# Scattering per-edge sums beside the node stage of a graph layer, from a DRAM spill, instead of inside the edge stage

## The chip, the cores and the metric

One core of a Trainium2 chip. The metric is device microseconds for one execution of the kernel; times are medians of the runs shown. The engines are named as the profile names them: PE (matrix products and transposes), DVE (vector), ACT (scalar functions), POOL (GpSimd, which here issues gathers and scatters and does some vector work), SP (issues the plain loads and stores).

## What is computed

One layer of a graph network over 100000 nodes of 128 features, with 50000 edges of 64 attributes, sorted by destination (`dst`). Destinations are denser at low node numbers: they are drawn as 100000 times the square of a uniform number.

```python
deg = max(zeros(n).at[dst].add(1.0), 1.0)
edge_weight = (deg[src] * deg[dst]) ** (-0.5)
edge_msg = relu(edge_attr @ W1e + b1e) @ W2e + b2e
agg = segment_sum((x[src] + edge_msg) * edge_weight[:, None], dst, n)
h = relu(((1 + gin_eps) * x + agg) @ W1n + b1n) @ W2n + b2n
out = h + x
out = out * rsqrt(mean(out * out) + RMS_EPS) * rms_w
result = layernorm(x + out)
```

## The kernel before

Four stretches follow each other. **Counting and lists**: the degree of every node is counted with one-hot matmuls (98 batches of 4 tiles of 128 edges), then DVE works out, for every edge, whether it continues the run of its predecessor (`cont`), the length of its run, the row to scatter to (`sca_i`), and the joins of runs that cross partitions (`same`, `fin_i`). Partition p holds 391 consecutive edges, so tile t is the t-th edge of every partition. Meanwhile SP fills the accumulator in DRAM (`agg_scratch`) with zeros, and POOL begins to gather rows `x[src]`, one indirect DMA of 128 rows per tile, into `xs`, a ring of 40 batches.

**Edges**: 98 batches. PE picks the source degrees (16 matmuls a batch, `pick_counts`), transposes the attributes and does the two matrix products; DVE masks (`pick_column`), reads out degrees (`degree`), adds the gathered rows (`messages`, which waits on `xs_in`) and keeps a running sum along each partition's edges (`sum_tile`); ACT scales messages by `ds` and the sums by `dd` into `scaled`, a ring of SR = 4 batches. `scaled` waits for the scatters of the batch four earlier (semaphores `scattered`). POOL scatters each tile of `scaled` (`scatter`), rows that end a run only, and between scatters issues the gathers that are left (`gather`): its queue is one hand-written order. DVE writes its part without loops, PE and ACT use loops.

**The hand-over**: when all scatters have landed, the sums that are left at the ends of partitions are joined by one matmul and added to `agg_scratch` by one indirect DMA that adds (`fin_added`). Only then does SP load the first block of `agg_scratch` (`ag`).

**Nodes**: 49 blocks of 16 x 128 nodes, four steps each, 196 steps. Each step PE transposes `xn` and `ag` into one bank, does two products and adds a bias; ACT moves `cT` and `hn`, squares with accumulation and takes the root (`rms`); DVE adds `res`, multiplies by the weight into a bank, gathers statistics of `z`; POOL scales `xn` by `rms` into `xsc`, which DVE adds to make `z`, and makes three of four output tiles (`on`), ACT the fourth. SP loads `xn` and `ag` four blocks ahead and stores `on`. `run` unrolls 16 steps and loops over them; the number of steps an operation lags behind is written into each `node_step`.

Of the kernel before, what the change touches and what calls it, by code (L numbers as in the profile page):

```python
# [5 lines left out]
class Count:  # L25


    def __init__(self, i, per, base, first=1):
        self.i, self.per, self.base, self.first = i, per, base, first

    def __add__(self, k):
        return Count(self.i, self.per, self.base + k, self.first)

    def __sub__(self, k):
        return Count(self.i, self.per, self.base - k, self.first)

    def __mul__(self, k):
        return Count(self.i, self.per * k, self.base * k, self.first)

    def __floordiv__(self, k):  # L40
        assert self.per % k == 0
        return Count(self.i, self.per // k, self.base // k, self.first)
# [5 lines left out]
def build(nc, x, src, dst, edge_attr, W1n, b1n, W2n, b2n, W1e, b1e, W2e, b2e, gin_eps, rms_w, out):  # L48
# [7 lines left out]
    P = 128  # L56
# [9 lines left out]
    T = -(-E // P)  # L66
    BATCHES = -(-T // TB)
    BATCHES += BATCHES % 2
    CW = BATCHES * TB
    LAST_P = E - (P - 1) * T  # L70
    FIN_B, FIN_J = (T - 1) // TB, (T - 1) % TB
    assert 0 < LAST_P < T and FIN_B == BATCHES - 1 and FIN_J < TB - 1

    NO_NODE = 2 * N
    XS = 40
    SR = 4
    EB = 4
    DR = 4
    TEMPS = 8
    DRAIN = 7  # L80
    XN_FREE = 20
    ROWS = (P - 1) // 16 * 16
# [16 lines left out]
    BLOCKS = -(-(NPP + 1) // BN)  # L99
    LASTC = NPP - (BLOCKS - 1) * BN  # L100
    assert 0 < LASTC < BN
# [5 lines left out]
    SPLIT = BLOCKS - 4  # L107

    agg_d = nc.dram_tensor("agg_scratch", (N + P, D), f32)
    agg_rows = agg_d[:, :]  # L110
    high_d = nc.dram_tensor("src_high_scratch", (CW * P,), f16)

    with ExitStack() as ctx:
# [31 lines left out]
        bias = sb("bias", [P, 2, TB, D], bf16)  # L145

# [7 lines left out]
        src_x = sb("src_x", [P, CW], i32)  # L154
        dst_x = sb("dst_x", [P, T + 2], i32)
        sca_i = sb("sca_i", [P, T], i32)
        dst_hi = sb("dst_hi", [P, CW])
        dst_step = sb("dst_step", [P, CW])
        src_lo = sb("src_lo", [P, CW])
        cont = sb("cont", [P, T])  # L160
        dd = sb("dd", [P, T])
        src_hi = sb("src_hi", [P, CW])
        high_b = sb("high_b", [BATCHES, W], f16)
        zeros = sb("zeros", [P, BN, D])
        digits = sb("digits", [P, HCH, 2, LOW], f16)
        ea = sb("ea", [P, 2, EB * TB, ED])
        highq = sb("highq", [P, 2, EB * W], f16)
        picks = sb("picks", [P, 2, HCH, W], f16)
        deg = sb("deg", [P, DR, TB])
        ds = sb("ds", [P, 2, TB])  # L170


        temps = [xs[:, XS - TEMPS + k, :, :].rearrange("p j d -> p (j d)")[:, 0:T] for k in range(TEMPS)]
        gidx, far, sca_f, eqn, new, fst, start, left = temps

        gidx_i = sb("gidx_i", [P, T], i32)
        dst_f = sb("dst_f", [P, T + 2])
        length = sb("length", [P, T])
        rows_b = sb("rows_b", [P, 3, P])
        low_m = sb("low_m", [P, P])  # L180
        up_m = sb("up_m", [P, P])
        same = sb("same", [P, P])
        apart3 = sb("apart3", [P, 3, P])
        edge3 = sb("edge3", [P, 3])
        fin_no_i = sb("fin_no_i", [P, 1], i32)
        fin_no = sb("fin_no", [P, 1])
        fin_len = sb("fin_len", [P, 1])
        fin_dd = sb("fin_dd", [P, 1])
        flag = sb("flag", [P, 2])
        away = sb("away", [P, 1])  # L190
        fin_f = sb("fin_f", [P, 1])
        fin_i = sb("fin_i", [P, 1], i32)


        counting = early.enter_context(ExitStack())

        def sb(name, shape, dt=f32):
            return counting.enter_context(nc.sbuf_tensor(name, shape, dt))

        hi_i = sb("hi_i", [P, T], i32)  # L200
        lo_i = sb("lo_i", [P, T], i32)
        src_hi_i = sb("src_hi_i", [P, CW], i32)
        src_lo_i = sb("src_lo_i", [P, CW], i32)
        oh_hi = sb("oh_hi", [P, 2, TB, HIGH], f16)
        steps = sb("steps", [P, 2, TB, P], f16)
        counting.close()
# [10 lines left out]
        summing.close()  # L217

        def sb(name, shape, dt=f32):
            return early.enter_context(nc.sbuf_tensor(name, shape, dt))  # L220

        picked = sb("picked", [P, TB, 2, LOW], f16)
# [4 lines left out]
        sums = sb("sums", [P, 2, TB, D])  # L227
        scaled = sb("scaled", [P, SR, TB, D])

# [4 lines left out]

        res = sb("res", [P, RR, TB, D])
        on = sb("on", [P, OR, BN, D])
        xn = sb("xn", [P, XR, BN, D])
# [3 lines left out]
        ag = sb("ag", [P, AR, BN, D])  # L241
        z = sb("z", [P, ZR, TB, D])
        squares = sb("squares", [P, 4, TB, D])
# [23 lines left out]
        before_in = sem("before_in")  # L267
# [24 lines left out]
        lengths_ready = sem("lengths_ready")  # L292
        dd_ready = sem("dd_ready")
        dd_scaled = sem("dd_scaled")
        lists_ready = sem("lists_ready")

        ea_in = sems("ea_in", 2)
        xs_in = sems("xs_in", XS)
        highq_in = sems("highq_in", 2)
# [6 lines left out]
        deg_ready = sem("deg_ready")  # L306
        ds_ready = sem("ds_ready")
# [8 lines left out]
        scaled_ready = sem("scaled_ready")  # L316
        scattered = sems("scattered", SR)
        fin_summed = sem("fin_summed")
        fin_scaled = sem("fin_scaled")
        fin_added = sem("fin_added")  # L320
# [52 lines left out]
        def run(eng, total, unroll, step, tail=0, head=1, peel=0, begin=0):  # L373


            rounds = total // unroll - peel
            for n in range(begin, head * unroll):
                step(n, n % unroll)
            with eng.Fori(head, rounds) as i:
                for u in range(unroll):  # L380
                    step(Count(i, unroll, u, head), u)
            for n in range(rounds * unroll, total + tail):
                step(n, n % unroll)

# [33 lines left out]
        ZERO_DMAS = BLOCKS + 2  # L418
        EA_TAIL = BATCHES - LAST_P // (EB * TB) * EB

        WEIGHTS = 8
        COUNTS = (0, 1, 6, 7)

        def ea_rows(b):

            return max(0, min(EB * TB, LAST_P - b * EB * TB))

        def ea_dmas(b):

            return 1 if ea_rows(b) == EB * TB else 3 if ea_rows(b) else 2  # L430

        def ea_loaded(b):

            if isinstance(b, Count):
                return (b // (2 * EB) + 1) * 16
            return 16 * sum(ea_dmas(k) for k in range(b // EB % 2, b // EB + 1, 2))

        def plain(b):

            return min(TB, T - 1 - b * TB)  # L440

        x_main = x[0:NPP * P, :].rearrange("(p i) d -> p i d", p=P)
        ag_main = agg_d[0:NPP * P, :].rearrange("(p i) d -> p i d", p=P)
        out_main = out[0:NPP * P, :].rearrange("(p i) d -> p i d", p=P)

        def store_step(eng, B, o, k):

            c, w = k * TB, min(TB, LASTC - k * TB)
            eng.wait_ge(fin_dve, SPB + k + 1)
            eng.wait_ge(fin_last, B * SPB + min(k + 1, SPB - 1))  # L450
            eng.dma_start(out_main[:, B * BN + c:B * BN + c + w, :], on[:, o, c:c + w, :]).then_inc(out_sent[o], 16)

        @block.sync
        def _(sp):
            sp.dma_start(src_x[:, 0:LAST_P], bass.AP(src.tensor, 0, [[T, P], [1, LAST_P]])).then_inc(src_first, 16)
            sp.wait_ge(src_padded, 1)
            sp.dma_start(src_x[0:ROWS, LAST_P:T], bass.AP(src.tensor, LAST_P, [[T, ROWS], [1, T - LAST_P]])
                         ).then_inc(src_rest, 16)
            sp.dma_start(src_x[ROWS:P - 1, LAST_P:T],
                         bass.AP(src.tensor, ROWS * T + LAST_P, [[T, P - 1 - ROWS], [1, T - LAST_P]])).then_inc(src_rest, 16)  # L460

            sp.wait_ge(zero_set, 1)

            def zero(first, last):
                for k in range(first, min(last, BLOCKS)):
                    c, w = k * BN, min(BN, NPP - k * BN)
                    need(sp, agg_zeroed[k % ZERO_AHEAD], 16 * (k // ZERO_AHEAD))
                    sp.dma_start(ag_main[:, c:c + w, :], zeros[:, 0:w, :]).then_inc(agg_zeroed[k % ZERO_AHEAD], 16)
# [8 lines left out]
            for lo, hi in ((1, 1 + ROWS), (1 + ROWS, P)):  # L477
                sp.dma_start(dst_x[lo:hi, 0:1], bass.AP(dst.tensor, lo * T - 1, [[T, hi - lo], [1, 1]]),
                             allow_slow_non_contiguous=True).then_inc(before_in, 16)
# [9 lines left out]
            def row_loads(b):  # L489
                n = min(EB, BATCHES - b * EB) * W  # L490
                need(sp, picks_ready, (b - 1) * EB)
                sp.dma_start(highq[:, b % 2, 0:n],
                             high_d[b * EB * W:b * EB * W + n].rearrange("(o c) -> o c", o=1).partition_broadcast(P)
                             ).then_inc(highq_in[b % 2], 16)

            def edge_loads(b):
                s, first, w, v = b % 2, b * EB * TB, min(EB * TB, T - b * EB * TB), ea_rows(b)

                def rows(lo, hi, n):
                    sp.dma_start(ea[lo:hi, s, 0:n, :].rearrange("p t d -> p (t d)"),  # L500
# [763 lines left out]
```

## Time and profile before

| | us |
|---|---|
| median of 3 runs | 1623.23 (1623.19 to 1623.78) |
| span of the profiled execution | 1621.4 |
| PE busy | 1376.2 (85%) |
| POOL busy | 1309.6 (81%) |
| DVE busy | 1294.2 (80%) |
| ACT busy | 1050.1 (65%) |

The profiled execution's span runs from its first to its last instruction. Busy time of an engine is summed over the whole span, so an engine can be full in one stretch and idle in another; the stretches have to be read apart. PE's granted clock is given as a share of 2.4 GHz, and 0.50 is its lower level. "Idle before" tells how long an engine stood just before a group of instructions, and who ended that. An indirect DMA's time on POOL is that of writing it out; when its data lands stands elsewhere.

### The profile page before, as it was taken

How to read it: one execution, taken by the hardware profiler on the slowest of the kernel's cores; microseconds unless marked ns; L12 is line 12 of the kernel's file. 1: busy time of each engine (PE TensorE's matmuls, PEld its weight loads, DVE VectorE, ACT ScalarE, POOL GpSimd, SP SyncE). 2: the span in 40 equal slices, each digit the busy share in tenths (PEclk: the TensorE clock that was granted, in tenths of full speed). 3: DMA queues.
4: the chain of work that ended last, by engine and by line, in shares of the span. 5: the costliest groups of instructions: out<-in, count | busy, mean ns of one | idle time of the engine just before them, and what ended most of it. 6: DMA issues, size and time to landing. Idle time of an engine off the chain costs nothing. (4 is left out here: it accounts for less than half of the span.)

```text
span 1621.4 us, 33827 instructions
## 1 busy us (share of the span) xinstructions
PE 1376.2 (85%) x7563; PEld 865.4 (53%) x7563; DVE 1294.2 (80%) x4160; ACT 1050.1 (65%) x3889; POOL 1309.6 (81%) x2146
## 2 busy tenths in 40 slices
PE   7995899888878888887878781499999999999993
PEld 4553455444434344443434340377777777777772
DVE  8999798767766766676666672099999999999998
ACT  7995254444444344344344342299999999999997
POOL 7777777777777777777777777369999999999997
PEclk9998899988999898899988895699999999999997
DMA  9999332222222222222222411436777777677763
GB/s 345 378 376 387 117 97 68 68 79 80 67 67 67 69 88 70 67 67 67 80 80 68 157 42 40 145 131 245 291 264 289 264 279 277 267 291 267 290 254 152
DMA packets 63860, 275.61 MB, mean 170 GB/s; under 512 B 17737, under 2 KB 20211, under 8 KB 39344
## 3 DMA queue, kind: packets, MB, share of 16 engines
q1 hardware_dynamic: 38066, 230.80, 38.1%
q0 software_dynamic: 25136, 43.60, 9.2%
q10 hardware_dynamic: 590, 0.53, 0.1%
q14 instruction: 53, 0.43, 0.1%
q8 instruction: 15, 0.25, 0.1%
HBM read 154.37 MB, written 128.19 MB: 174 GB/s over the span
## 5 line engine op out<-in xcount | busy, mean ns | idle before, releaser
L600 POOL DMA_INDIRECT xs<-in_x,src_x x391 | 393.5, 1006 | 119.3 <-issue 104.8
L607 POOL DMA_INDIRECT agg_scratch<-scaled,sca_i x390 | 392.8, 1007 | 118.8 <-issue 106.3
L1157 PE MATMUL bank<-digits,picks 128*128 128x512 f16 x1568 | 414.4, 412 | 0.0
L731 ACT ACTIVATE scaled<-sums,dd 128x128 f32<-128x128 f32 x390 | 124.5, 390 | 442.8 <-DMA agg_scratch<-scaled,sca_i 442.8
L641 POOL TENSOR_SCALAR xsc<-xn,rms 128x128 f32<-128x128 f32 x784 | 277.5, 371 | 61.9 <-issue 18.1
L963 DVE SCALAR_TENSOR_TENSOR sums<-sums,cont,weights 128x128 f32<-128x128 f32 x391 | 135.1, 345 | 235.8 <-issue 218.2
L943 DVE SCALAR_TENSOR_TENSOR picked<-iota_h,src_lo,bank 128x512 f16<-128x512 f16 x392 | 288.6, 737 | 9.1 <-PE bank L1157 8.2
L779 ACT ACTIVATE squares<-res 128x128 f32<-128x128 f32 x784 | 257.6, 437 | 0.0
L1157 PEld LDWEIGHTS bank<-digits,picks 128*128 128x128 f16 x1568 | 165.0, 105 | 172.5 <-issue 49.9
L655 POOL TENSOR_SCALAR on<-z,neg_mean,rstd 128x128 f32<-128x128 f32 x564 | 244.3, 443 | 0.0
L1214 PEld LDWEIGHTS bank<-w2n,hn 128*128 128x128 f32 x1568 | 205.8, 191 | 70.5 <-issue 64.6
L1175 PE MATMUL bank<-eaT,w1e 64*128 64x512 f32 x196 | 123.3, 712 | 128.3 <-ACT eaT L703 128.2
L779 ACT ACTIVATION_READ_ACCUMULATOR squares<-res 128x1 f32 x784 | 224.8, 330 | 0.0
L1214 PE MATMUL bank<-w2n,hn 128*128 128x128 f32 x1568 | 206.7, 275 | 0.4 <-ACT hn L766 0.4
L1237 PE MATMUL bank<-cT,w1n 128*128 128x512 f32 x392 | 201.6, 596 | 0.2 <-ACT cT L761 0.2
L1051 DVE TENSOR_TENSOR res<-bank,xn 128x512 f32<-128x512 f32 x196 | 133.0, 679 | 50.3 <-PE bank L1214 49.1
L1077 DVE BATCH_NORM_STATS2 stats<-z 128x6 f32<-128x128 f32 x784 | 168.7, 274 | 0.0
L766 ACT ACTIVATE hn<-bank,b1n_c 128x512 f32<-128x512 f32 x196 | 158.9, 811 | 4.0 <-PE bank L1237 4.0
L861 DVE TENSOR_SCALAR picks<-highq,high_no 128x512 f16<-128x512 f16 x392 | 151.1, 387 | 10.4 <-PE bank L1157 10.3
L761 ACT ACTIVATE cT<-bank 128x512 f32<-128x512 f32 x196 | 139.5, 712 | 27.8 <-PE bank L1230 27.8
L1230 PE MATMUL bank<-ident,ag 128*128 128x128 f32 x784 | 118.6, 274 | 31.1 <-DMA ag<-agg_scratch 31.1
L836 DVE TENSOR_SCALAR oh_hi<-iota_h,dst_hi 128x782 f16<-128x782 f16 x392 | 131.4, 421 | 3.3 <-PE bank L1135 3.3
(153 smaller groups left out, 2336.1 us busy)
## 6 DMA issues: line engine op xcount, KB each, us to landing
agg_scratch<-zeros SPq DMA_DIRECT2D x48, 1024.0 KB
xn<-in_x SPq DMA_DIRECT2D x48, 1024.0 KB, 8.8
out<-on SPq DMA_DIRECT2D x48, 1024.0 KB, 4.9
ag<-agg_scratch SPq DMA_DIRECT2D x47, 1024.0 KB, 6.8
highq<-src_high_scratch SPq DMA_DIRECT2D x24, 512.0 KB, 3.9
ea<-in_edge_attr SPq DMA_DIRECT2D x21, 512.0 KB, 3.7
xs<-in_x,src_x POOLq DMA_INDIRECT x391, 2.7
agg_scratch<-scaled,sca_i POOLq DMA_INDIRECT x390, 2.2
```

The source lines that it names most:

```text
L600: pool.indirect_dma_start(out=xs[:, b % XS, j, :], out_offset=None, in_=x, in_offset=bass.IndirectOffsetOnAxis(ap=src_x[:, t:t + 1], axis= ...
L607: pool.indirect_dma_start(out=agg_rows, out_offset=bass.IndirectOffsetOnAxis(ap=sca_i[:, t:t + 1], axis=0), in_=scaled[:, b % SR, j, :], i ...
L641: last = pool.tensor_scalar(xsc[:, s % 2, j, :], xn[:, xsl, h + j, :], rms[:, s, j:j + 1], 1.0, ALU.mult, ALU.mult)
L655: last = pool.tensor_scalar(on[:, o, h + j, :], z[:, v, j, :], neg_mean[:, v // SPB, h + j:h + j + 1], rstd[:, v // SPB, h + j:h + j + 1], ...
L766: act.activation(hn[:, s, :], ps[2 + s][:, :], ACT.Relu, bias=b1n_c[:, 0:1]).then_inc(hn_ready, 1)
L779: last = act.activation(squares[:, s, j, :], res[:, s, j, :], ACT.Square, accum_out=ssq[:, v // SPB, s * TB + j:s * TB + j + 1])
L861: return dve.tensor_scalar(picks[:, b % 2, c, :], highq[:, b // EB % 2, b % EB * W:(b % EB + 1) * W], high_no[:, c:c + 1], None, ALU.is_equal)
L943: return dve.scalar_tensor_tensor(picked[:, j, :, :], iota_h[:, 0:LOW].unsqueeze(1).to_broadcast([P, 2, LOW]), src_lo[:, b * TB + j:b * TB ...
L1077: last = dve.bn_stats(stats[:, (v // SPB) % 2, (v % SPB) * TB + j, :], z[:, v, j, :])
L1157: last = pe.matmul(ps[COUNTS[tile]][:, :], picks[:, s, c, tile * P:(tile + 1) * P], digits[:, c, :, :].rearrange("p d l -> p (d l)"), star ...
L1214: last = pe.matmul(ps[4 + s][:, j * P:(j + 1) * P], hn[:, s, j * P:(j + 1) * P], w2n[:, :], start=False, stop=j == TB - 1)
L1237: pe.matmul(ps[2 + s][:, :], w1n[:, :], cT[:, s, :], start=True, stop=True).then_inc(hn_done, 1)
```

## The change

Edges are now dealt out in G = 7 groups of 7168, 56 tiles each (T = 392): group 0 holds the last edges, that is the highest nodes, group 6 the first. Node blocks are 2048 consecutive nodes, and the highest come first.

- **Spill.** Run sums are no longer scaled after summing: run lengths are known ahead, and `floor_degrees` multiplies them into the degrees, so that `ds` carries them. SP writes the sums of each pair of batches to `sums_scratch` in DRAM (`spill`). ACT's `scaled` is gone.
- **POOL's order.** All 392 gathers come first (`xs` is a ring of 34 batches), then 28 chunks of 14 tiles are loaded back into `staged` (three slots) by direct DMAs on POOL's own queue (`reload`), and each tile is scattered from there. Seven joins, one per group, each with an adding DMA (`join`), which raises `group_done`. After the last join POOL goes on to node work.
- **Joins.** One matmul per group between edge batches on PE (`join_tails`), copied by ACT into `joined`.
- **Nodes by group.** SP reads, for each block, how many groups it needs (`wait_for_groups`, with counts worked out in the list stage) and waits for them before it loads `ag`.
- **Alone.** For steps 0 to 47 (`solo`, ALONE = 48) DVE and ACT do POOL's share: DVE multiplies `xn` by `rms` and adds in one operation per tile, and makes one `on` of four; ACT makes three. From step 48 POOL has its old share.
- Lists per group: `dst` and `src` are loaded in nine pieces, `left` is filled by six doubling steps, 21 transposes instead of 3. Edge loads are per pair of batches with four slots. The edge parts of PE and ACT, and SP's node part, are written out without loops.

```diff
@@ sizes @@
+    G = 7
+    T = -(-E // (P * G * 2 * TB)) * G * 2 * TB
+    TG = T // G
-    XS = 40
-    SR = 4
+    XS = 34
+    SUMP = 4
+    SPILL_LAG = 7
+    CHUNK = 14
+    STAGES = 3
+    ALONE = 48
@@ SP @@
+            def spill(q):
+                sp.wait_ge(summed, (q + 1) * 2 * TB)
+                need(sp, spilled[q % 2], 16 * (q // 2))
+                sp.dma_start(spill_d[:, q * 2 * TB:(q + 1) * 2 * TB, :], sums[:, q % SUMP, :, :]).then_inc(spilled[q % 2], 16)
...
+            for q in range(ER, PAIRS):
+                edge_loads(q)
+                row_loads(q)
+                if q >= SPILL_LAG:
+                    spill(q - SPILL_LAG)
...
-            sp.wait_ge(fin_added, 16)
+            def wait_for_groups(B):
+                groups = sp.value_load(thr_i[0:1, B:B + 1], min_val=16, max_val=16 * G)
+                sp.wait_ge(group_done, groups)
+
+            wait_for_groups(0)
@@ POOL @@
+                if j == 0 and b >= XS:
                     pool.wait_ge(msg_ready, b - XS + 1)
...
+            def reload(k):
...
+                if k >= STAGES:
+                    pool.wait_ge(scattered[k % STAGES], chunk_scatters(k - STAGES))
+                pool.dma_start(staged[:, k % STAGES, :, :], spill_d[:, k * CHUNK:(k + 1) * CHUNK, :]
+                               ).then_inc(reloaded[k % STAGES], 16)
             def scatter(t):
-                pool.wait_ge(scaled_ready, t + 1)
+                k, j = t // CHUNK, t % CHUNK
+                if j == 0:
+                    pool.wait_ge(reloaded[k % STAGES], 16 * (k // STAGES + 1))
+                if j == CHUNK // 2:
+                    reload(k + STAGES - 1)
+                if t % TG == TG - 1:
+                    return
...
-            for t in range(T - 1):
-                scatter(t)
-                for g in range(t * (T - ahead) // beside, (t + 1) * (T - ahead) // beside):
-                    if ahead + g < T:
-                        gather(ahead + g)
+            for t in range(XS * TB, T):
+                gather(t)
+            for k in range(STAGES - 1):
+                reload(k)
+            for t in range(T):
+                scatter_on(t)
+            join(G - 1)
+            pool.wait_ge(group_done, 16 * G)
...
-                if live(m, STEPS):
+                if live(m, STEPS) and not solo(m):
...
-            run(pool, STEPS, SPB * XR, node_step, tail=15, head=3)
+            run_nodes(pool, node_step, 15, ALONE)
@@ ACT @@
-                    for j in range(plain(m) if isinstance(m, int) else TB):
-                        t = m * TB + j
-                        act.wait_ge(summed, at(t + 1))
-                        act.activation(scaled[:, q, j, :], sums[:, r, j, :], ACT.Copy, scale=dd[:, bass.ds(at(t), 1)]
-                                       ).then_inc(scaled_ready, 1)
...
+                    share = 3 if solo(m) else 1 if not isinstance(B, int) or B < SPLIT else 2 if B < BLOCKS - 2 else 1 if B < BLOCKS - 1 else 2 if m < STEPS - 1 else 0
@@ DVE, node steps @@
+                if live(m, STEPS) and solo(m):
...
+                    for j in range(TB):
+                        last = dve.scalar_tensor_tensor(z[:, v, j, :], xn[:, xsl, h + j, :], rms[:, v % 4, j:j + 1],
+                                                        ps[7][:, j * D:(j + 1) * D], ALU.mult, ALU.add)
+                    last.then_inc(z_ready, 1)
+                if live(m, STEPS) and not solo(m):
+                    dve.wait_ge(xsc_ready, at(m + 1 - ALONE))
```

## Rows read from the trace of the kernel before

**Rows 1.** Costliest groups of the page: busy, mean ns, idle before, releaser
```profile
L600 POOL DMA_INDIRECT xs<-in_x,src_x x391 | 393.5, 1006 | 119.3 <-issue 104.8
L607 POOL DMA_INDIRECT agg_scratch<-scaled,sca_i x390 | 392.8, 1007 | 118.8 <-issue 106.3
...
L731 ACT ACTIVATE scaled<-sums,dd 128x128 f32<-128x128 f32 x390 | 124.5, 390 | 442.8 <-DMA agg_scratch<-scaled,sca_i 442.8
...
L963 DVE SCALAR_TENSOR_TENSOR sums<-sums,cont,weights 128x128 f32<-128x128 f32 x391 | 135.1, 345 | 235.8 <-issue 218.2
```

**Rows 2.** Busy time by stretch: length, engines, PE clock, DMA share, GB/s
```profile
200.00:220.00 20.00, 20.00 (x105) 10.89 (x103) 18.55 (x62) 11.10 (x35) 15.12 (x17) 1.00 0.37 104
300.00:900.00 600.00, 493.50 (x2173) 248.04 (x2172) 408.78 (x1328) 251.60 (x770) 460.51 (x459) 0.90 0.24 71
980.00:1028.00 48.00, 1.65 (x6) 1.25 (x6) 7.30 (x19) 9.97 (x34) 36.73 (x38) 0.50 0.11 37
1100.00:1500.00 400.00, 400.00 (x2677) 315.97 (x2676) 397.78 (x1303) 400.00 (x1727) 379.67 (x987) 1.00 0.73 277
```
The engines in order: PE, PE's weight loads, DVE, ACT, POOL, each with its number of instructions.

**Rows 3.** `messages` on DVE: two of the timeline, and the line's summary
```profile
208.95 0.69 DVE L973 TENSOR_TENSOR msg<-bank,xs 128x512 f32<-128x512 f32 x1
...
245.98 0.68 DVE L973 TENSOR_TENSOR msg<-bank,xs 128x512 f32<-128x512 f32 x1
...
L973 DVE TENSOR_TENSOR msg<-bank,xs x98: 676/683/692, 189.9 to 993.6; 128x512 f32<-128x512 f32 x98
```

**Rows 4.** Timeline, a gather and the hand-over: start, duration, engine, idle before
```profile
207.22 0.94 POOL L600 DMA_INDIRECT xs<-in_x,src_x  x1 [0.30 <-issue]
...
1025.76 0.98 POOL L607 DMA_INDIRECT agg_scratch<-scaled,sca_i  x1 [0.30 <-issue]
...
1030.11 1.60 POOL L628 DMA_INDIRECT agg_scratch<-scaled,fin_i  x1 [2.08 <-issue]
...
1033.52 1.75 SPq L537 DMA_DIRECT2D ag<-agg_scratch  x4
...
1036.25 1.11 PE L1230 MATMUL bank<-ident,ag 128*128 128x128 f32 x4 [31.09 <-DMA ag<-agg_scratch]
```

**Rows 5.** Timeline of the node stage and its last outputs
```profile
1053.51 0.69 DVE L1100 TENSOR_TENSOR z<-bank,xsc 128x512 f32<-128x512 f32 x1
...
1190.55 0.68 DVE L1100 TENSOR_TENSOR z<-bank,xsc 128x512 f32<-128x512 f32 x1
...
1204.21 0.38 PE L1210 MATMUL bank<-bias,ones_b 128*128 128x512 bf16 x1
...
1207.05 0.38 PE L1210 MATMUL bank<-bias,ones_b 128*128 128x512 bf16 x1
...
1611.21 3.25 ACT L790 ACTIVATE on<-z,offset,rstd 128x128 f32<-128x128 f32 x8
...
1611.93 2.44 DVE L1110 TENSOR_SCALAR on<-z,neg_mean,rstd 128x128 f32<-128x128 f32 x9
```

**Rows 6.** Timeline, DVE's first use of `dst`
```profile
4.95 0.52 DVE L820 TENSOR_SCALAR hi_i<-dst_x 128x391 int32<-128x391 int32 x1 [1.79 <-DMA dst_x<-in_dst]
```

**Rows 7.** Timeline of the list stage, DVE and PE
```profile
147.13 1.98 PE L1142 MATMUL bank<-ident,cnt 128*128 128x128 f32 x8 [4.38 <-DVE cnt L858]
...
150.56 1.21 DVE L877 TENSOR_TENSOR cnt<-sums_t 128x1016 f32<-128x1016 f32 x1
...
155.07 0.48 DVE L886 CAST xs<-gidx_i 128x391 f32<-128x391 int32 x1
...
168.54 0.15 DVE L922 CAST fin_i<-fin_f 128x1 int32<-128x1 f32 x1
```

**Rows 8.** DMA issues of the page: count, KB each, median us to landing
```profile
xn<-in_x SPq DMA_DIRECT2D x48, 1024.0 KB, 8.8
```

**Rows 9.** Timeline, gathers beside counting and beside the list stage
```profile
124.37 1.03 POOL L600 DMA_INDIRECT xs<-in_x,src_x  x1 [0.30 <-issue]
...
150.96 1.66 POOL L600 DMA_INDIRECT xs<-in_x,src_x  x1 [0.30 <-issue]
```

More of the change, by code:

```diff
@@ L145, in build, with sb @@
         bias = sb("bias", [P, 2, TB, D], bf16)
+        sca_i = sb("sca_i", [P, T], i32)
+        fin_i = sb("fin_i", [P, G], i32)
+        same = sb("same", [P, G, P])
+        joined = sb("joined", [P, G, D])
+        thr_i = sb("thr_i", [1, BLOCKS], i32)
+        counting = ctx.enter_context(ExitStack())
+        def sb(name, shape, dt=f32):
+            return counting.enter_context(nc.sbuf_tensor(name, shape, dt))
+        hi_i = sb("hi_i", [P, T], i32)
+        lo_i = sb("lo_i", [P, T], i32)
+        src_hi_i = sb("src_hi_i", [P, T], i32)
+        src_lo_i = sb("src_lo_i", [P, T], i32)
+        oh_hi = sb("oh_hi", [P, 2, TB, HIGH], f16)
+        steps = sb("steps", [P, 2, TB, P], f16)
+        counting.close()
+        listing = ctx.enter_context(ExitStack())
+        def sb(name, shape, dt=f32):
+            return listing.enter_context(nc.sbuf_tensor(name, shape, dt))
+        temps = [sb(name, [P, T]) for name in ("gidx", "far", "sca_f", "eqn", "new", "fst", "start", "left", "keep")]
+        gidx, far, sca_f, eqn, new, fst, start, left, keep = temps
+        listing.close()
+        def sb(name, shape, dt=f32):
+            return ctx.enter_context(nc.sbuf_tensor(name, shape, dt))
+        staged = sb("staged", [P, STAGES, CHUNK, D])
         persistent, early = ctx, ctx.enter_context(ExitStack())
@@ L166, in build @@
[L166 to L178, printed above, removed]
@@ L200, in build @@
[L200 to L206, printed above, removed]
+        flags = sb("flags", [P, 2, G])
+        fin_f = sb("fin_f", [P, G])
+        block_i = sb("block_i", [1, BLOCKS], i32)
+        block_f = sb("block_f", [1, BLOCKS])
+        thr_f = sb("thr_f", [1, BLOCKS])
@@ L525, in load_block @@
[L525 to L532 removed]
+                        rows(FULL_P, FULL_P + 1, v)
@@ L615, in _, with scatter_on @@
+            def scatter_on(t):
+                if t >= TG and t % TG == JOIN_AT:
+                    join(t // TG - 1)
+                scatter(t)
+            pool.wait_ge(src_first, 48)
+            for t in range(XS * TB):
                 gather(t)
@@ L895, in _ @@
-            link(dve.tensor_reduce(edge3[:, 0:1], left[:, :], mybir.AxisListType.X, ALU.max))
-            dve.tensor_copy(rows_b[:, 0, :], dst_f[:, T:T + 1].to_broadcast([P, P]))
-            dve.tensor_copy(rows_b[:, 1, :], start[:, T - 1:T].to_broadcast([P, P]))
-            dve.tensor_copy(rows_b[:, 2, :], edge3[:, 0:1].to_broadcast([P, P])).then_inc(ends_ready, 1)
-            dve.memset(cont[:, 0:1], 0.0)
-            dve.memset(sums[:, 1, TB - 1, :], 0.0)
-            link(dve.scalar_tensor_tensor(sca_f[:, :], eqn[:, :], SKIP, here, ALU.mult, ALU.add))
@@ new lines, in _ @@
+            dve.tensor_copy(rows_b[:, 2, :, :], left_g[:, :, 0:1].to_broadcast([P, G, P])).then_inc(ends_ready, 1)
+            dve.tensor_copy(block_f[:, :], block_i[:, :])
+            dve.memset(thr_f[:, :], 1.0)
+            dve.wait_ge(tops_in, 16)
+            link(dve.tensor_copy(tops_f[:, :], tops_i[:, :]))
+            for k in range(G - 1):
+                link(dve.scalar_tensor_tensor(thr_f[:, :], block_f[:, :], tops_f[:, k:k + 1], thr_f[:, :],
+                                              ALU.is_le, ALU.add))
@@ new lines, in _ @@
+            for g, row in turned(1):
+                dve.tensor_reduce(segs[:, 0, g], row, mybir.AxisListType.X, ALU.max)
+            for g, row in turned(2):
+                last = dve.tensor_reduce(segs[:, 1, g], row, mybir.AxisListType.X, ALU.max)
+            link(last)
+            for s in range(1, G - 1):
+                dve.tensor_tensor(segs[:, 0, G - 1 - s:G - s], segs[:, 0, G - 1 - s:G - s], segs[:, 0, G - s:G - s + 1], ALU.max)
+                link(dve.tensor_tensor(segs[:, 1, s:s + 1], segs[:, 1, s:s + 1], segs[:, 1, s - 1:s], ALU.max))
@@ new lines, in _ @@
+            for k, mask in ((1, low_m), (2, up_m)):
+                for g, row in turned(k):
+                    last = dve.tensor_tensor(masked[:, g, :], row, mask[:, :].unsqueeze(1).to_broadcast([P, row.shape[1], P]),
+                                             ALU.mult)
+                link(last)
+                link(dve.tensor_reduce(segs[:, 1 + k, :], masked[:, :, :], mybir.AxisListType.X, ALU.max))
+            link(dve.tensor_tensor(masked[:, :, :], same[:, :, :], up_m[:, :].unsqueeze(1).to_broadcast([P, G, P]), ALU.mult))
@@ L1199, in _ @@
             turn_inputs(0, 0)
-            run(pe, BATCHES, 2 * EB, edge_step, tail=1, peel=EA_TAIL // (2 * EB) + 1)
-            pe.wait_ge(summed, T)
-            pe.matmul(ps[2][:, 0:D], same[:, :], sums[:, FIN_B % 2, FIN_J, :], start=True, stop=True
-                      ).then_inc(fin_summed, 1)
+            for b in range(BATCHES + JOIN_STEP + 1):
+                edge_step(b, b)
+            pe.wait_ge(msg_ready, BATCHES)
+            pe.wait_ge(deg_picked, BATCHES)
+            pe.wait_ge(joined_ready, G)
             def node_step(n, u):
```

624 lines of the change are left out of this document (353 added, 271 removed).

## Prediction

> **What bounds the kernel now.** I read the page's costliest groups first, then the busy table by stretch, then the order of time at both ends of the edge stage. The kernel has four stretches: counting and lists until about 170 us, edges from there to 1028, the hand-over, and nodes from 1036 to 1621.4. In the costliest groups POOL's gathers and scatters take 1006 and 1007 ns each and leave POOL idle only 0.3 us before each one (119.3 / 391, 118.8 / 390), a gap put down to issue; ACT meanwhile waits 442.8 us, before `scaled`, for scatters to free a slot [rows 1]. So POOL's queue sets the edge stage: 160 gathers go ahead, then 390 scatters and 231 gathers, 621 in about 813 us, 1.31 us each. The busy table agrees: from 300 to 900 PE is busy 494 of 600 us and DVE 409, and PE's granted clock is 0.90 of 2.4 GHz; from 980 to 1028 POOL works alone, with PE at its lower level (0.50) [rows 2]. The edge stage without this bound stands in the trace too. Before the first scatters press, between 209 and 246 us, `messages` comes every 6.17 us (37.03 / 6) and PE is 100% busy at clock 1.00; over all 98 batches it came every 8.3 us ((993.6 - 189.9) / 97) [rows 2, 3].
> The hand-over: the last scatters are 1.28 us apart (0.98 + 0.30), the adding DMA starts at 1030.1 and takes 1.6, `ag` is issued at 1033.5 and PE starts nodes at 1036.3 [rows 4]. In the node stage PE is full (400 of 400 us) at clock 1.00, with ACT 400, DVE 398 and POOL 380 beside it [rows 2]; a step lasts 2.84 us (two bias matmuls, 1204.21 and 1207.05) [rows 5]. All four engines are tight there, so whoever takes over POOL's share slows the step.
>
> **The change, part by part.** I follow POOL, since it has the most left to do: 392 gathers, 385 scatters (56 x 7 less 7 tails), 28 reloads, 7 adding DMAs, and it takes up node work, at step 48, only after the last of these.
> Start of the edges. `dst` comes in 9 loads behind a DVE memset instead of 3; before, DVE had `dst` at 4.95 us [rows 6]. Six more issues at about 0.45 us, and the rows of 124 and 127 partitions in place of 112 and 15: bounds +3 and +12, I take +6, since the issues alone make up the lower end. DVE's list work ran from 155.07 to 168.7 (13.6 us) [rows 7]. It now has 21 transposes for 3 (8 took 1.98, so some 5 us), six doubling steps for `left` and some ten operations 896 wide (1016 wide took 1.21, so about 1.07 each) [rows 7], less the long reciprocal of `length`: I add up some 32 us, so +18 (bounds +10 and +26). `messages(0)` goes from 189.9 [rows 3] to about 213.
> Edges. What made ACT wait is gone, and ACT loses `scaled` (390 instructions). PE's work per batch is the same, so the period falls to PE's 6.17 [rows 3]. DVE's work per batch is the same in number; the joins on PE, one per 14 batches, wait for a sum made some batches before. 49 spills of 0.5 MB go on SP's queue behind the loads of a pair seven later; their sums are then done and the next loads are three pairs ahead, so I cost them at nothing. The cover is that lead; without it each spill would hold the loads for its 4 us or so.
> Gathers. With 34 slots the gather of batch b waits for message b-34, so the last four follow message 63: 213 + 63 x 6.17 + 0.7 + 4 x 1.29 = 608. POOL idles about 95 us on the way, since four gathers take 5 us of each 6.17.
> Reload. No direct DMA on POOL's queue stands in the trace. Nearest rows: the gap alone (0.3) and the adding DMA with its gap (1.6 + 0.3) [rows 4], and beyond that end nothing excludes 3. It covers 128 rows, as a scatter does, so I take a scatter's 1.0 + 0.3. The first has to land: 1 MB lands in 8.8 us beside other work [rows 8]; I take 7 with its issue. Later ones are issued one and a half chunks (27 us) ahead, and are hidden; their issue is not: 26 x 1.3 = 34 (8 to 85).
> Scatters. 385 x 1.295 = 499. The ends: 1.25, a gather on a quiet chip (0.94 + 0.31) [rows 4], and 1.34, a gather beside full DMA queues and a full DVE (1.03 + 0.31) [rows 9]: 481 and 516. Joins: 7 x 1.9 = 13, and 4 for the last to wait and land [rows 4].
> POOL's end: 608 + 7 + 499 + 34 + 13 + 4 = **1165**.
> The other engines. The last message is at 213 + 97 x 6.17 = 812, its sums some 10 us later, the last spill lands in about 4, `ag` 3 later: PE starts nodes at about 828, and z(0) comes 17 later (1036.25 to 1053.51) [rows 4, 5], at 845. Alone, ACT does two more `on` a step at 0.39 to 0.41 (8 in 3.25) [rows 5]: 2.84 + 0.8 = 3.65. DVE trades a 0.60 us `z` for four pieces of 0.26 to 0.345 [rows 1] and gains one `on` of 0.27 [rows 5]: 3.5 to 3.9. So z(47) is done near 845 + 47 x 3.65 = 1017, and z(48), which needs POOL's `xsc`, waits some 147 us. That is the new stall, and the step's own pace is hidden by it unless it passes 6.8 us. Behind the wait on DVE stands everything: `on`, statistics, then PE (which needs `res`) and ACT.
> The rest. Before, z(48) began at 1190.55, 431 before the end [rows 5]. After POOL's end come `xsc` (1.4), that 431, and two debts: ACT still owes three `on` a step for steps 37 to 47, 11 x 0.8 = 9, and PE starts cold, about 1. Groups cost nothing: group 0 is added near 615 + 92 = 707, ahead of 828, and all are in by 1165.
> Sum: 1165 + 1.4 + 431 + 10 = 1607 against the profiled span of 1621.4. The median, 1623.23, lies 1.8 above the span, so the time is **1609 us**, 0.9% less. Of the 208 us by which nodes start earlier (1036 - 828), the stall takes back 147, the 47 slower steps 38 and the debts 10.
>
> A rule that speaks against this. The row: beside DVE's back-to-back `oh_hi` a gather took 1.03 us against 0.94, and at worst 1.66 in the list stage [rows 4, 9]. The Trainium skill (SBUF — State Buffer, "Who interferes with whom") says that a DVE instruction in a 2-port mode shuts GpSimd out of a shared port while GpSimd writes DMA descriptors; `on` on DVE beside the scatters could be such a one. By an example of the same page ("A bandwidth-pool intuition that's wrong": 620 ns becoming 3100) a scatter could become several times dearer; the rows here show a tenth to three quarters. What it would do here at the worst row is rival (c).
>
> **The rivals.**
> (a) POOL's new direct DMA is dear: slower. Place: 26 reloads in POOL's queue between scatters, each holding all behind it. The sum has 14 us to spare, so it decides at 1.3 + 14 / 26 = 1.8 us a reload with its gap; at 3 us, 1609 + 44 = 1653. For: the adding DMA, also unlike a plain scatter, takes 1.6 [rows 4]. Against: the reload has as many rows as a scatter and reads no list. 15%.
> (b) PE's clock dips in the edges as it did from 300 to 900 [rows 2]: period 6.17 / 0.9 = 6.85, 64 x 0.68 = 44, 1653. For: that row. Against: where PE was never idle it stood at 1.00 [rows 2]. 7%.
> (c) The scatters beside the node stage are held up by DVE, as in the worst row: 250 of them from about 845 on, each 0.65 us more (1.66 + 0.31 against 1.3): 163, 1772. For: one row of 1.66 [rows 9]. Against: DVE at 18.6 of 20 us left POOL at 0.94 [rows 2, 4]. 4%.
> (d) The change doesn't do what it says: nodes wait for every group, and start at 1165. Then 1165 + (1621.4 - 1033.5) + 2 = 1755. The count each block waits for is worked out in the lists, so I see no cause. 2%.
> (e) All unknown costs at their good end: reloads 0.6, scatters 1.25, lists +10, loads +3: 18 + 17 + 8 + 3 less, 1563. Below that POOL's own work forbids to go far: its 812 operations need about 1055 us without one wait. 12%.
>
> **How the numbers follow.** The forecast has 60%: 1609 with 1592 to 1630 around it, as lists and scatters vary. 0.2% of the time, 3.2 us, is about what a measurement can tell from no change. Of the forecast's 60, 51 fall below 1620, 6 within and 3 above; (e) is faster, (a) to (d) slower: faster 0.63, same 0.06, slower 0.31. The range takes in (e)'s middle and (a) and (b), and leaves out (c), (d) and the edges: 1570 to 1662.
>
> **What would show it.** Right: `messages` every 6.17 us with PE at clock 1.00; POOL without a gap from about 608 to 1165 at 1.3 per scatter; PE's first node transpose near 828; then over 100 us with DVE waiting for `xsc` on POOL, ended by POOL's last adding DMA; after that steps of 2.84. Wrong: no stall of that kind (POOL is done before step 48, or steps alone take over 6 us), a gap in POOL's queue before scatters (reloads that land late, spills that come late), edges whose period is not PE's, or a node stage after POOL's return that is longer than 442.

## The result, and the profile after

The changed kernel takes 1620.22 us, median of 13 runs (1618.73 to 1622.08), beside 1623.57 for the kernel before (1622.6 to 1624.91, 13 runs): ratio 0.998, 95% interval 0.9972 to 0.9988. A gain of 0.2%, about the least that can be told from none, where 0.9% was forecast. The profiled execution's span is 1617.9 us, against 1621.4.

POOL's costliest groups come first (line, engine, operation, out<-in, count | busy us, mean ns | idle before, and who ended it):

```profile
L662 POOL DMA_INDIRECT xs<-in_x,src_x x392 | 383.2, 978 | 225.9 <-DVE msg L1106 126.0 <-issue 92.6 <-PE bank L1289 7.3
L688 POOL DMA_INDIRECT agg_scratch<-staged,sca_i x385 | 381.6, 991 | 125.0 <-issue 113.9 <-DMA staged<-sums_scratch 8.0 <-DMA agg_scratch<-staged,sca_i 3.0
L677 POOL DMA_DIRECT2D staged<-sums_scratch x28 | 16.9, 604 | 0.0
L701 POOL DMA_INDIRECT agg_scratch<-joined,fin_i x7 | 11.2, 1602 | 3.9 <-issue 3.9
```

Gathers and scatters cost nearly what they did in [rows 1] (978 and 991 ns for 1006 and 1007), with the same gap of 0.3 us; the new direct DMA, L677, takes 0.60 us and has no gap. ACT's `scaled` with its 442.8 us of waiting is gone. The busy table by stretch (length, then busy us of PE, weight loads, DVE, ACT, POOL, then PE's granted clock) answers [rows 2], and the line of `messages` (duration min/median/max, first and last start) answers [rows 3]:

```profile
220.00:800.00 580.00, 580.00 (x2923) 309.84 (x2921) 536.26 (x1781) 256.81 (x758) 381.86 (x398) 1.00 0.47 148
...
1040.00:1140.00 100.00, 0.00 (x0) 0.00 (x0) 0.00 (x0) 0.00 (x0) 76.88 (x80) 0.50 0.18 55
...
1300.00:1500.00 200.00, 187.01 (x1221) 145.10 (x1220) 181.56 (x594) 183.93 (x791) 173.81 (x450) 0.99 0.66 253
...
L1106 DVE TENSOR_TENSOR msg<-bank,xs x98: 674/683/687, 217.1 to 810.8; 128x512 f32<-128x512 f32 x98
```

The edge stage is PE's now: 580 of 580 us at clock 1.00, one batch every 6.12 us ((810.8 - 217.1) / 97). From 1040 to 1140 POOL works alone. And from 1300 to 1500 nobody is full any more: PE 187 of 200 us, ACT 184, where in [rows 2] both were full. POOL's timeline (start, duration, idle before) answers [rows 4]:

```profile
613.01 1.19 POOL L677 DMA_DIRECT2D staged<-sums_scratch  x2
622.24 1.04 POOL L688 DMA_INDIRECT agg_scratch<-staged,sca_i  x1 [8.03 <-DMA staged<-sums_scratch]
...
1146.43 0.98 POOL L688 DMA_INDIRECT agg_scratch<-staged,sca_i  x1 [0.30 <-issue]
1149.50 1.60 POOL L701 DMA_INDIRECT agg_scratch<-joined,fin_i  x1 [2.08 <-issue]
1152.97 4.21 POOL L733 TENSOR_SCALAR xsc<-xn,rms 128x128 f32<-128x128 f32 x12 [1.87 <-DMA agg_scratch<-joined,fin_i]
```

DVE's timeline answers [rows 5]: the end of the forecast wait at z(48), and then one turn of DVE's node loop (16 steps written out, seven rounds):

```profile
1154.42 0.69 DVE L1243 TENSOR_TENSOR z<-bank,xsc 128x512 f32<-128x512 f32 x1 [151.24 <-POOL xsc L733]
...
1276.47 0.69 DVE L1184 TENSOR_TENSOR res<-bank,xn 128x512 f32<-128x512 f32 x1 [1.87 <-issue]
...
1278.21 0.86 DVE L1210 BATCH_NORM_STATS2 stats<-z 128x6 f32<-128x128 f32 x4
1282.66 0.69 DVE L1243 TENSOR_TENSOR z<-bank,xsc 128x512 f32<-128x512 f32 x1 [3.59 <-issue]
```

"issue" means that DVE waited for nothing that the profile shows. The label alone does not say why: in [rows 1] it stands on 218.2 us before `sums` too, in a part that DVE writes without loops. Here the waits (total us, times, longest) count one such pause before `z` at each of the six turns between seven rounds, and the profile's queue table (packets, MB) has nearly twice the instruction packets, 53 before:

```profile
DVE z L1243 <- POOL xsc L733: 151.2, 1, 151.2
DVE z L1243 <- issue: 17.0, 6, 3.6
...
q14 instruction: 104, 0.85, 0.2%
```

So the stall stands where the forecast had it, and behind it is one that it did not have. From z(48) to the end it took 463.5 us (1617.9 - 1154.4) against 431 before [rows 5].

### The profile page after: what moved, and what is told of

The parts are those of the page before. It is cut to its first block and busy times, and to the rows that moved or that the text cites. A ratio compares the mean times of both kernels' runs of the same rounds, so it can differ in the third digit from the quotient of the medians.

```text
span 1617.9 us, 32576 instructions
## 1 busy us (share of the span) xinstructions
PE 1332.8 (82%) x7593; PEld 855.7 (53%) x7593; DVE 1331.8 (82%) x4384; ACT 1004.2 (62%) x3697; POOL 1186.3 (73%) x1841
## 5 line engine op out<-in xcount | busy, mean ns | idle before, releaser
L688 POOL DMA_INDIRECT agg_scratch<-staged,sca_i x385 | 381.6, 991 | 125.0 <-issue 113.9
L1311 PE MATMUL bank<-digits,picks 128*128 128x512 f16 x1568 | 371.8, 380 | 0.0
L811 ACT ACTIVATE he<-bank,b1e_c 128x512 f32<-128x512 f32 x98 | 67.4, 688 | 330.1 <-PE bank L1329 330.1
L733 POOL TENSOR_SCALAR xsc<-xn,rms 128x128 f32<-128x128 f32 x592 | 210.1, 375 | 66.8 <-DVE z L1243 37.4
L1243 DVE TENSOR_TENSOR z<-bank,xsc 128x512 f32<-128x512 f32 x148 | 98.1, 663 | 168.3 <-POOL xsc L733 151.2
L1376 PE MATMUL bank<-bias,ones_b 128*128 128x512 bf16 x196 | 75.1, 383 | 157.2 <-DVE res L1184 157.2
L875 ACT ACTIVATION_READ_ACCUMULATOR squares<-res 128x1 f32 x784 | 189.3, 253 | 0.0
L751 POOL TENSOR_SCALAR on<-z,neg_mean,rstd 128x128 f32<-128x128 f32 x420 | 183.9, 452 | 0.0
L1184 DVE TENSOR_TENSOR res<-bank,xn 128x512 f32<-128x512 f32 x196 | 133.0, 679 | 35.2 <-PE bank L1380 28.9
L886 ACT ACTIVATE on<-z,offset,rstd 128x128 f32<-128x128 f32 x302 | 146.7, 553 | 0.4 <-DVE offset L1150 0.4
L1202 DVE TENSOR_TENSOR bank<-res,bank 128x512 f32<-128x512 f32 x196 | 133.6, 682 | 0.1
```

Of the source, the lines that this page charges most:

```text
L688: pool.indirect_dma_start(out=agg_rows, out_offset=bass.IndirectOffsetOnAxis(ap=sca_i[:, t:t + 1], axis=0), in_=staged[:, k % STAGES, j, : ...
L733: last = pool.tensor_scalar(xsc[:, s % 2, j, :], xn[:, xsl, h + j, :], rms[:, s, j:j + 1], 1.0, ALU.mult, ALU.mult)
L751: last = pool.tensor_scalar(on[:, o, h + j, :], z[:, v, j, :], neg_mean[:, v // SPB, h + j:h + j + 1], rstd[:, v // SPB, h + j:h + j + 1], ...
L875: last = act.activation(squares[:, j, :], res[:, s, j, :], ACT.Square, accum_out=ssq[:, v // SPB, s * TB + j:s * TB + j + 1])
L1202: dve.tensor_tensor(ps[7][:, :], res[:, s, :, :].rearrange("p j d -> p (j d)"), ps[6][:, :], ALU.mult).then_inc(q_ready, 1)
L1311: last = pe.matmul(ps[COUNTS[tile]][:, :], picks[:, s, c, tile * P:(tile + 1) * P], digits[:, c, :, :].rearrange("p d l -> p (d l)"), star ...
```

## The experiments

**Where the loop lies in DVE's instructions.** Instructions are counted in the built program, waits, register steps and the branch included: DVE's node loop has 276 before and 292 after. First theory: the pauses come from its place, against stretches of 256 instructions. `filler` is a tile of as many columns as there are fills; a fill takes 0.06 us. Each ratio is to the kernel before as it ran beside the experiment, with a median of 1622.28 to 1625.04 us.

```diff
+                if isinstance(m, int) and m == ALONE:
+                    for f in range(128):
+                        dve.memset(filler[:, f:f + 1], 0.0)
```

> The changed kernel with 128 fills of one column each in DVE's instruction stream, just ahead of its wait for xsc at step 48 (some 0.06 to 0.1 us each, 8 to 13 us, inside a wait of 151 us). Theory: the six pauses of 1.9 + 3.6 us at the start of a round of DVE's node loop come from where the loop's 292 instructions lie in the stream (the loop starts some 16 to 20 instructions ahead of a multiple of 256, so that it reaches into three stretches of 256); 128 instructions later it lies in two. Then no pause is left, z(48) to the end falls from 463.5 us to about 437, and the time from 1620.2 to about 1593.5. Rival 1, the pauses belong to each new round of the loop wherever it lies (a wait on a register, SP's loads of a round): they stay, and the time stays at 1620. Rival 2, the pauses are covered by other engines' slack: they go, but the time stays within 5 us of 1620.

Measured: 1620.75 us (1617.69 to 1623.2), ratio to before 0.9975 (0.9966 to 0.9985). All six pauses stayed, at the same instructions (`z` 16.6 us in six, longest 3.4). A miss: either rival 1 holds, or 256 is the wrong length.

```profile
DVE z L1247 <- issue: 16.6, 6, 3.4
...
q14 instruction: 105, 0.86, 0.2%
```

> The same with 256 fills (15 to 25 us, still inside the wait of 151 us). Theory: 256 instructions later the loop lies against the stretches of 256 as it did, so the pauses are back at the same instructions (res and z at the start of a round, 1.9 and 3.6 us), and the time is 1620. A rival in which any shift, or the breathing space ahead of the loop, takes the pauses away: 1593.5, as with 128.

Measured: 1619.87 us (1617.86 to 1622.33), six pauses before `z`, 17.0 us. As expected, but after the first miss it tells nothing between length and rival. Its instruction packets:

```profile
q14 instruction: 106, 0.87, 0.2%
```

The kernel before, with its loop moved:

```diff
+            for f in range(180):
+                dve.memset(filler[:, f:f + 1], 0.0)
             run(dve, STEPS, SPB * XR, node_step, tail=16, head=2)
```

> The kernel before with 180 fills of one column each on DVE ahead of its node stage, where DVE idles some 25 us for POOL. Its node loop has 276 instructions and 10 rounds, and without the fills shows no pause. Theory: moved by 180 the loop starts some 17 instructions ahead of a multiple of 256 and reaches into three stretches; pauses of some 5 us appear at each of the 9 turns of the loop, 9 x 4.45 = 40 us (4.45 = what six pauses cost the changed kernel, 26.7 / 6), time 1663. Rival, the pauses belong to something that the change added (the register waits of a loop that begins at round 5, spilled sums, SP's wait for groups): none appear, and the time stays at 1623.6.

Measured: 1676.19 us (1669.8 to 1678.54), ratio 1.0322 (1.0305 to 1.034), 51 us more than before (1625.04 beside it); 40 were expected. Its waits, the two pauses of one of its turns, and its instruction packets:

```profile
DVE z L1101 <- issue: 23.1, 9, 2.6
...
1224.10 0.69 DVE L1052 TENSOR_TENSOR res<-bank,xn 128x512 f32<-128x512 f32 x1 [3.51 <-issue]
...
1229.06 0.69 DVE L1101 TENSOR_TENSOR z<-bank,xsc 128x512 f32<-128x512 f32 x1 [2.60 <-issue]
...
q14 instruction: 100, 0.81, 0.2%
```

Nine turns, nine pauses before `z`, in a kernel that had none: its place makes them, not anything that the change added. The rival that put them down to the change falls. That leaves the length. The queue table answers it: 128 fills added one instruction packet (105), 256 two (106), so a packet is 128 instructions. Of the 47 packets more in this run (100 for 53) the 180 fills account for two at most, and the other 45 are five for each of nine turns. With 128 in place of 256 every kernel so far fits, as the next expectation works out, and that says what 64 fills must do.

> The changed kernel with 64 fills on DVE ahead of its wait at step 48. Moves by 128 and 256 instructions left all six pauses at the same instructions, a move of 180 made pauses in the kernel before, and with ALONE = 96 (moved by 345) there were none in the last loop. Theory as mended: the stretches are of 128 instructions, and a loop that reaches into four of them pauses at each turn while one in three does not. Counted from the instruction at which the second pause falls, the changed kernel's loop starts some 110 instructions into a stretch and ends 402 past its beginning (four stretches; so with 128 and 256 fills), the loop of before at 60 to 336 (three), before with 180 fills 111 to 387 (four), ALONE = 96 71 to 363 (three). 64 fills give 46 to 338, three stretches: no pause, z(48) to the end about 437 us, 1620 - 27 = 1593. Rival, the pauses belong to this loop wherever it lies, and what differed with ALONE = 96 is its rounds: they stay, 1620.

Measured: 1594.32 us (1593.64 to 1595.05), ratio to before 0.9827 (0.9811 to 0.9844). Its timeline at the turn, its stretch from 1300 to 1450 and its instruction packets:

```profile
1275.19 0.69 DVE L1185 TENSOR_TENSOR res<-bank,xn 128x512 f32<-128x512 f32 x1
...
1277.94 0.67 DVE L1247 TENSOR_TENSOR z<-bank,xsc 128x512 f32<-128x512 f32 x1
...
1300.00:1450.00 150.00, 149.15 (x988) 118.54 (x1003) 149.23 (x488) 150.00 (x648) 142.27 (x370) 1.00 0.73 277
...
q14 instruction: 75, 0.61, 0.1%
```

No "issue" pause is left at the turns, so the rival (they belong to this loop wherever it lies) falls; PE and ACT are full again, z(48) to the end takes 437.1 us (1591.9 - 1154.8), and 30 packets fewer are fetched than with 128 fills, five for each of six turns. 64 operations that compute nothing are worth 26 us. Of these, 17.0 stood before `z`. The other pause of a turn, before `res`, carries three labels in the changed kernel; DVE's waits there sum to 34.2 us, and to 24.1 with 64 fills, so that some 10 went there:

```profile
DVE res L1184 <- PE bank L1380: 28.9, 16, 12.9
...
DVE res L1184 <- ACT squares L875: 3.4, 2, 1.7
DVE res L1184 <- issue: 1.9, 1, 1.9
...
DVE res L1185 <- PE bank L1384: 24.1, 17, 13.2
```

The first three lines are of the changed kernel, the last is of the kernel with 64 fills.

> 118 fills, ten short of a whole stretch of 128. Theory: the loop starts 100 instructions into a stretch and ends at 392, still four stretches, so the pauses stay (time near 1620), but the end of the first stretch now falls ten instructions later in the round: the pause of 3.4 us stands no longer ahead of the first z of a round but some ten instructions on, at the second step's q (bank<-res,bank) or its statistics; the pause of 1.9 us at the turn itself stays at the first res. Rival, the pause belongs to z (its wait for xsc on a register's value): it stays at the first z.

Measured: 1608.34 us (two runs, 1607.56 and 1609.13), ratio to before 0.9912 (0.9893 to 0.9932). The turn, and the waits:

```profile
1277.38 0.69 DVE L1185 TENSOR_TENSOR res<-bank,xn 128x512 f32<-128x512 f32 x1 [2.10 <-issue]
...
1279.88 0.67 DVE L1247 TENSOR_TENSOR z<-bank,xsc 128x512 f32<-128x512 f32 x1
...
1282.98 0.87 DVE L1211 BATCH_NORM_STATS2 stats<-z 128x6 f32<-128x128 f32 x4 [1.23 <-issue]
...
DVE stats L1211 <- issue: 5.0, 6, 1.7
```

The first pause stayed before `res`. The second moved with the end of the stretch, off `z` and onto the next step's statistics; the rival (the pause is `z`'s own) falls. It also became shorter, 5.0 us in six for 17.0, so the time came out 12 us below the expected 1620. That fits a fetch that starts at the turn, with ten more instructions to work off meanwhile; it was not shown apart.

**POOL's queue sets z(48).** Base: the kernel with 64 fills.

```diff
-                pool.dma_start(staged[:, k % STAGES, :, :], spill_d[:, k * CHUNK:(k + 1) * CHUNK, :]
-                               ).then_inc(reloaded[k % STAGES], 16)
+                for h in range(2):
+                    lo = h * (CHUNK // 2)
+                    pool.dma_start(staged[:, k % STAGES, lo:lo + CHUNK // 2, :],
+                                   spill_d[:, k * CHUNK + lo:k * CHUNK + lo + CHUNK // 2, :]
+                                   ).then_inc(reloaded[k % STAGES], 16)
...
-                    pool.wait_ge(reloaded[k % STAGES], 16 * (k // STAGES + 1))
+                    pool.wait_ge(reloaded[k % STAGES], 32 * (k // STAGES + 1))
```

> The changed kernel with 64 fills (1594.3 us, z(48) at 1154.8), and each reload issued as two DMAs of 7 tiles in place of one of 14: 28 more issues on POOL's queue, the same bytes. In the trace of the changed kernel a reload took 0.60 us with no gap. Theory: its price is by issue and rows (128 a piece), and POOL's queue sets the end, so each us put on it is a us at the end: 28 x 0.6 = 16.8, z(48) at 1171, time 1611. Rival 1, the price goes by bytes: halves cost 0.3 each, nothing moves, 1594. Rival 2, the steps past the stall have slack that takes up a later POOL: z(48) at 1171 but the time under 1600.

Measured: 1607.8 us (1605.71 to 1608.7), 13.5 us more than with whole reloads, z(48) at 1171.7 (1154.8).

```profile
L680 POOL DMA_DIRECT2D staged<-sums_scratch x56 | 32.7, 601 | 0.0
...
L1250 DVE TENSOR_TENSOR z<-bank,xsc x148: 619/676/692, 1171.7 to 1594.9; 128x512 f32<-128x512 f32 x148
```

Half the bytes cost the same 0.60 us, so rival 1 falls: the price goes by the issue, or by its 128 rows, which halving leaves as they are, and not by bytes. 15.8 us more of it on POOL's queue (32.7 - 16.9) came as 16.9 at z(48), and as 14.7 in the span (1606.6 - 1591.9), so rival 2 falls as well. The 2 us between are less than the spread of these runs.

**How many steps to do without POOL.** One line each:

```diff
-    ALONE = 48
+    ALONE = 96
```

> The changed kernel with ALONE = 96 in place of 48: POOL takes no part in the first 96 node steps. z(0) was at 837.9 and z(47) at 1000.4, 3.46 us a step. Theory of the sum: the end is set by the later of POOL's end (1153) and the steps done without POOL, plus the steps that are left at 2.84 us. z(95) comes at 837.9 + 95 x 3.46 = 1167, with up to 9 us for two turns of the loop of these steps, so 1167 to 1176; the stall of 151 us at step 48 is gone; from z(96) on there are 48 steps fewer than from z(48), 436.8 - 48 x 2.84 = 300 us: end at about 1473 to 1480, time 1475 to 1483, without pauses in the last loop, which lies in two stretches of 256 here. Rival: scatters become dearer, or the blocks of high steps wait for their groups, so that nodes stall in SP's wait for groups: then a gap on PE for ag and a time over 1520. Rival 2: the stall costs nothing since POOL's end sets the time by itself: 1620.

Measured: 1485.08 us (1484.32 to 1486.83), ratio to before 0.9145 (0.913 to 0.916). That is 2 above the expected 1475 to 1483. The stall is gone: POOL's last adding DMA starts at 1149.2 (1149.5 with 48), POOL then waits for ACT's `rms`, the last `z` without POOL comes at 1174.3 (1167 to 1176 expected), and the first with POOL at 1177.0:

```profile
L1235 DVE SCALAR_TENSOR_TENSOR z<-xn,rms,bank x384: 242/339/347, 838.1 to 1174.3; 128x128 f32<-128x128 f32 x192
...
L1243 DVE TENSOR_TENSOR z<-bank,xsc x100: 618/676/687, 1177.0 to 1469.1; 128x512 f32<-128x512 f32 x100
```

Two things changed at once here. The last loop lies elsewhere in DVE's instructions and shows no pause, so against the kernel with 64 fills, which has none either, the hand-over itself brought 109 us (1594.3 - 1485.1) of the 135.

> ALONE = 80. With 96 the first step with POOL came at 1177, 305.6 us before the end, and a step of that stage took 2.95 us; steps without POOL took 3.54. Theory of the later of two ends: z(79) comes at 838 + 79 x 3.54 = 1118, POOL ends at 1153, so a stall of about 33 us is left, z(80) starts at 1154.4, and the end is 305.6 + 16 x 2.95 = 353 later: span 1507, time 1510. Rival, that POOL's end has no part in it and each 16 steps taken from POOL are worth the same (135 us for 48 steps, 45 for 16): 1620 - 90 = 1530.

Measured: 1503.3 us (1501.94 to 1503.91), ratio 0.9262 (0.9247 to 0.9278). The stall is back at 35.2 us (33 expected):

```profile
DVE z L1243 <- POOL xsc L733: 35.2, 1, 35.2
...
L1243 DVE TENSOR_TENSOR z<-bank,xsc x116: 620/676/692, 1156.2 to 1488.7; 128x512 f32<-128x512 f32 x116
```

The rest from z(80), 346 us (1502.2 - 1156.2), is 7 below the forecast of 353. A step with POOL is 2.85 us ((437.1 - 346.0) / 32, from 64 fills) and not 2.95, which makes 1.6 over 16 steps; the other 5 lie in the 305.6 us taken over from the run with 96, where no stall goes before. That they are work which ACT still owed there, and which a stall of 35 us lets it finish, would fit but was not shown. The rival (45 us for each 16 steps) falls.

> ALONE = 112. Theory of the later of two ends: POOL has long been done, the steps without it end at 838 + 112 x 3.54 = 1234, and 305.6 - 16 x 2.95 = 258 us are left: span 1493, time 1495, some 10 more than with 96, since each of the 16 further steps is 0.6 us dearer without POOL. Rival, each 16 steps taken from POOL are worth the same 45 us: 1485 - 45 = 1440.

Measured: 1498.15 us (1496.73 to 1500.75), ratio 0.9234 (0.9218 to 0.9249). The last `z` without POOL comes at 1234.6 (1234 expected), the first with POOL at 1237.3:

```profile
L1243 DVE TENSOR_TENSOR z<-bank,xsc x84: 620/676/692, 1237.3 to 1483.9; 128x512 f32<-128x512 f32 x84
```

Dearer than 96, as the theory of the later of two ends has it: with 80 POOL's end sets the time, with 112 the steps without POOL do, and 96 lies next to the crossing. The rival (each 16 steps worth the same) falls. Of the 13 us above 96, where 10 were expected, a part can be pauses: DVE's "issue" waits at the turns of the loop without POOL are 7.8 us here and 3.6 with 96.

ALONE = 96 with its loops moved as well:

```diff
+            for f in range(30, 70):
+                dve.memset(filler[:, f:f + 1], 0.0)
             dve.wait_ge(dst_in, DST_DMAS * 16)
...
+                if isinstance(m, int) and m == ALONE:
+                    for f in range(30):
+                        dve.memset(filler[:, f:f + 1], 0.0)
```

> ALONE = 96 (1485.1 us) with 40 fills at the head of DVE's work and 30 ahead of step 96. With ALONE = 96 DVE has a loop of its own for the steps without POOL, 343 instructions, which starts 107 into a stretch of 128 and reaches into four; at its two turns DVE pauses 1.65 and 1.53 us. With the fills it lies at 18 to 361, three stretches, and the last loop at 12 to 304, three as well. Theory: the two pauses go, and z(96) and the end come some 3 us earlier: 1482. Rival, a longer loop pauses wherever it lies: 1485.

Measured: 1484.38 us (1483.98 to 1485.6), ratio to before 0.9147 (0.9132 to 0.9162): not to be told from 1485.08, so the 3 us expected were not found. The two pauses at the turns went (DVE's waits before `res` have no "issue" left), and the instruction packets fell from 89 to 79, again five for each turn; that a longer loop pauses wherever it lies is ruled out, though the time is what that rival gave. Even so, z(95) came only 0.7 us earlier, 1173.6 for 1174.3: DVE then waited 0.2 to 0.3 us for PE at those places, and what the pauses had held up was mostly made up again.

## Why the prediction was wrong

**The step that failed is "The rest".** It took the 431 us from z(48) to the end as the old kernel had them, plus 1.4 and debts of 10, 442 after POOL's end; measured are 464.9 (1617.9 - 1153.0). It reused a duration measured in a loop without asking what the loop's own place adds: the change lengthens DVE's stream ahead of the loop and the loop itself, and pushes it into a fourth stretch of 128 instructions. The prediction's own signs of being wrong name it: a node stage after POOL's return that is longer than 442. With 64 fills the same rest is 438.6 (1591.9 - 1153.3): the debts were about 6 (437.1 - 431), and the pauses cost 26.

The other steps, against the trace:

| step | forecast | measured |
|---|---|---|
| first `messages` | 213 | 217.1 |
| period of a batch | 6.17 | 6.12 |
| first scatter | 615 | 622.2 |
| a reload on POOL | 1.3 | 0.60 |
| a scatter with its gap | 1.295 | 1.29 |
| POOL's end | 1165 | 1153.0 |
| z(0) | 845 | 837.9 |
| steps alone, each | 3.65 | 3.46 |
| stall at z(48) | 147 | 151.2 |
| from POOL's end to the end | 442 | 464.9 |

The prediction gives a `z` on DVE 0.60 us, where [rows 5] have 0.68 to 0.69; it enters only the check of the steps alone, and not the sum.

The mechanism held up to z(48): POOL's queue is the bound, the stall lies where it was forecast, and the first scatter, 7 us late (4 of them from the start), was more than made up by 26 reloads at 0.7 less each (18 us). That POOL's end, 12 us early, hid half of the 23 that the rest was too long was luck: the two have separate causes, cheap reloads and the place of DVE's loop. Without the pauses the time would have been 1594 (the kernel with 64 fills), 15 below the forecast, within its range.

The rivals. (a) A dear reload: no, 0.60; even two issues a chunk, 1.2 us, stay below the 1.8 at which it would have decided. (b) PE's clock: 1.00 through the edges. (c) Scatters held by DVE: no. The scatters' line from 860 to 960, where DVE is full (148.8 of 150 us from 850 to 1000), and from 1030 to 1140, where it idles:

```profile
L688 POOL DMA_INDIRECT agg_scratch<-staged,sca_i x74: 982/984/1140, 860.4 to 959.7; - x74
...
L688 POOL DMA_INDIRECT agg_scratch<-staged,sca_i x83: 982/984/1027, 1030.0 to 1140.0; - x83
```

A median of 984 ns in both. The exclusive port of the Trainium skill (SBUF — State Buffer, "Who interferes with whom") shows no effect on scatters beside these DVE operations; whether any of them held that port is not shown. (d) Nodes started long before the last group (z(0) at 837.9, the last adding DMA at 1149.5). (e) The reloads came out at its good end; the scatters (1.29 with the gap) and the start of the edges (217.1) did not.

A rival was missing: that the loop pays for its place. The Trainium skill (Runtime: NRT & Kernel Launch, "Instruction fetch mechanics") has the rule: a taken branch whose target is not in the window that the engine holds forces a fetch before it can go on. The trace agrees in kind (six turns, six pauses, five instruction packets a turn). It differs in the size of a block: the page has the engine hold two blocks of 256 instructions, while here a move by 128 changes nothing, packets are of 128, and a loop that lies in three of them turned without a pause and one in four did not. How much the engine holds at once was not measured by itself; only these loops of 276, 292 and 343 instructions were.

## What to carry to other kernels

A change that adds instructions ahead of a tight loop, or to it, can slow that loop without touching its work: where a trace shows "issue" pauses at each turn of a loop, and the count of instruction packets has grown with them, move the loop by some instructions that do nothing, in the cover of a wait, before looking for another cause. A stall that a forecast itself works out (147 us for z(48)) is the next change to make: setting the point of hand-over near where the two ends meet brought 135 us, 26 of them from the pauses that went with it; the change as it stood brought 3. And a price that is measured in a loop holds for that loop at that place only.

## What was not expected of the hardware

- The place of a loop in DVE's instructions is worth 26 us of 1620 in the changed kernel (4.4 us a turn) and 51 us of 1625 in the kernel before (5.7 a turn).
- The second pause of a turn was smaller where the first stretch ends later in the round: 2.8 us on the average 16 to 20 instructions in, 0.8 ten instructions later (17.0 / 6 and 5.0 / 6). Only these two places were tried in the changed kernel.
- A direct DMA on POOL's queue takes 0.60 us with no gap, whether it moves 14 or 7 tiles, where a scatter of one tile takes 0.99 and a gap of 0.3.
